# Third parts of Q and K on GpSimd, the down weights rounded during the chunk loop, and VectorE's steps of the head in another order

## The chip, the cores and the metric

One core of one Trainium2 chip runs the whole kernel. The metric is the device time of one execution in microseconds.

## The reference

The input x has 4 batches of 1024 tokens of 128 features. It is normalised without gain, giving xn. The output is x + attention(xn) + ffn(xn). The attention has 16 heads of size 8 with a softmax over all 1024 tokens. The FFN quantises its input, its weights and its hidden values to FP4 in blocks of 16:

```python
scale = maximum(max(abs(xb)) / 6.0, 1e-12)
q = _GRID[searchsorted(_MID, abs(xb / scale))] * sign(xb) * scale
gate = fp4_linear(x, w_gate); y = fp4_linear(x, w_up)
return fp4_linear(silu(gate) * y, w_down)
...
x = x + attn(xn) + ffn(xn)
```

## The kernel before, in words

The kernel has a head, 16 groups and a tail. Five engine programs, one for each of SP (DMA issue), GpSimd, VectorE, ScalarE and TensorE, run in their own written order and meet at semaphores.

**The head** works in 8 chunks of 512 tokens (4 tiles of 128). For a chunk, ScalarE normalises x to `xn` (line 881), TensorE turns it (L1032) and makes Q and K in two PSUM banks and V in a third (`qkv`, L1040 and L1044). Q and K are split into three bf16 parts. ScalarE writes the first part (`first_parts`, L896), VectorE the remainder `qk_r` (`remainders`, L696), ScalarE the second part (`second_part`, L910), VectorE the third (`third_parts`, L704). SP stores the parts of a chunk in 12 DMAs (`store_parts`, L313), 6 behind the third part of Q and 6 behind that of K. It does so for chunks 0 and 1, waits for their landing, loads the stacks of group 0 (`load_stacks`, L319) and then stores chunks 2 to 7. `qk_p` holds two chunks, so the first part of chunk c waits until the stores of chunk c - 2 have landed.

In the same loop VectorE quantises `xn`. `block_scales` (L245 to L251) takes the block maxima, the scale, its reciprocal and a factor just below one. `offset_x` scales (L254), masks the exponent (L258) and makes a rounding offset (L261). `round_x` adds and subtracts the offset (L682, L684). `restore_x` scales back into `xq` (L254). TensorE turns xq (L1052), ScalarE evacuates it (`xq_turned`, L916), TensorE multiplies it with the gate and up weights (`gate_up`, L1060 and L1062), ScalarE takes the SiLU (L922), and VectorE the product, called a gate (L711), four for each chunk. `qkv` of the next chunk stands between the second and the third `gate_up` on TensorE. ScalarE's order in pass c is xq_turned(c), xn_turned(c+1), two SiLU, first_parts(c+1), values(c+1), normalised(c+2), two SiLU, second parts of c+1.

VectorE's order in pass c of `for c in range(-1, CHUNKS)` is third parts of c, scales of c+1, gates 0 and 1 of c, the rounding steps of c+1 with the remainders of c+1 ahead of the restore, gates 2 and 3. The last pass has the block maxima of the first two h units (`h_maxima`, L718) ahead of its gates, and the reciprocals (`h_inverses`, L724) behind them.

**The down weights.** VectorE makes all weight scales at about 10 us and rounds the gate and up weights. The down weights (352 columns) wait: GpSimd scales them when all gates are done (`scale_down`), VectorE masks and offsets them between the fourth and the fifth row maximum (`down_offset`), and GpSimd rounds them (`round_down`, L505, L507, L254). GpSimd otherwise does nothing between the first 15 us and the h scales (L448).

**Row maxima.** For each group and half TensorE computes scores (L1094) into two double banks and VectorE reduces each to maxima (L762), 16 in a half, turns them (L770), and GpSimd splits them into three bf16 rows (L538 to L545), which SP brings into the Q stack. Group 0's first half and half of the second run ahead of the group loop. A group is bound by TensorE and VectorE together; hidden FFN work of GpSimd runs beside it.

Of the kernel before, what the change touches and what calls it, by code (L numbers as in the profile page):

```python
# [5 lines left out]
F32 = mybir.dt.float32  # L6
# [7 lines left out]
P = 128  # L14
# [6 lines left out]
CT = 4  # L21
# [55 lines left out]
def build(nc, x, wqkv, bqk_in, bv_in, wout, bout, wgate, wup, wdown, out):  # L77
# [10 lines left out]
    with ExitStack() as ctx:  # L88
# [82 lines left out]
        zero32 = sb("zero32", [P, 32], F32)  # L171
        mrem = sb("mrem", [P, 2, 32], F32)
# [69 lines left out]
        def block_scales(dve, src, n, scales, at, done):  # L242
# [4 lines left out]
            nc.vector.tensor_scalar(sc, am, 1.0 / 6.0, 1e-12, ALU.mult, ALU.max).then_inc(quant_step, 1)  # L247
# [3 lines left out]
            nc.vector.tensor_scalar(rs, r0, 1.0 - 2.0 ** -23, None, ALU.mult).then_inc(done, 1)  # L251
# [8 lines left out]
        def round_offset(b):  # L260
            return nc.vector.tensor_scalar(b, b, 1.0, 1.5 * 2.0 ** 22, ALU.max, ALU.mult)  # L261

# [156 lines left out]
        def _(pool):  # L419
# [7 lines left out]
            nc.gpsimd.memset(zero32[:, :], 0.0)  # L427
            nc.gpsimd.memset(wout_last[:, :], 0.0)
# [67 lines left out]
            def scale_down():  # L496


                pool.wait_ge(gated, CHUNKS * CT)
                times_scale(nc.gpsimd, w_a[:, down], w_nat[:, down], amax_w[:, 3, downs], FF // BLOCK).then_inc(w_scaled, 1)  # L500
# [63 lines left out]

            for u in range(2):
                scales_h(u)
            scale_down()
            split_h(0)
            round_down()
# [13 lines left out]
        def _(dve):  # L583
# [76 lines left out]
            def scales_x(c):  # L660

                dve.wait_ge(xn_ready, c + 1)

                block_scales(dve, xn[:, c % 2, :], CW // BLOCK, amax, WSTEPS + c * XSTEPS, quant_step)

            xa, xb = q_tmp[:, 0, :], q_tmp[:, 1, :]

            def offset_x(c):

                at = WSTEPS + c * XSTEPS  # L670
                dve.wait_ge(quant_step, at + 4)
                times_scale(nc.vector, xa, xn[:, c % 2, :], amax[:, 3, :], CW // BLOCK).then_inc(quant_step, 1)
                dve.wait_ge(quant_step, at + 5)
                binades(xa, xb).then_inc(quant_step, 1)
                dve.wait_ge(quant_step, at + 6)
# [16 lines left out]
            def remainders(c):  # L692

                for qk in range(2):
                    dve.wait_ge(part1, c * 2 + qk + 1)
                    nc.vector.scalar_tensor_tensor(out=qk_r[:, qk, :], in0=(bank[1], obank)[qk][:, :],  # L696
                                                   scalar=bqk[:, qk:qk + 1], in1=qk_p[:, c % 2, qk, 0, :],
                                                   op0=ALU.add, op1=ALU.subtract).then_inc(rem1, 1)

            def third_parts(c):  # L700

                for qk in range(2):
                    dve.wait_ge(part2, c * 2 + qk + 1)
                    nc.vector.tensor_tensor(qk_p[:, c % 2, qk, 2, :], qk_r[:, qk, :], qk_p[:, c % 2, qk, 1, :],  # L704
# [613 lines left out]
```

## Time and profile before

| | |
|---|---|
| median of 3 runs | 790.25 us (789.3 to 790.9) |
| the profiled execution | 790.49 us, its span 788.7 us |
| mean granted TensorE clock | 0.967 |
| TensorE / VectorE / ScalarE / GpSimd busy | 93% / 92% / 82% / 42% |

The span is what the trace covers, from the first to the last instruction. A row of a timeline gives start and length in us, the engine, the line, what is written from what, the count of merged instructions, and in brackets the idle time ahead of it with what ended it. Neighbouring instructions of an engine overlap in their rows by about 0.1 us, so the distance between starts is what one costs.

### The profile page before, as it was taken

What the parts mean: (1) busy time and instruction counts of PE and PEld (TensorE: products, weight loads), DVE (VectorE), ACT (ScalarE), POOL (GpSimd) and SP (SyncE); (2) the same over time, 40 slices, a digit from 0 to 9 for tenths busy, and PEclk for the clock granted to TensorE, in tenths of its full rate; (3) what the DMA queues carried; (4) which work ended last, traced back from release to release, by engine and by line L of the source; (5) the groups of instructions that cost most, each with busy time, mean ns of one, the idle gap of its engine ahead of it and who ended that gap; (6) DMA issues with size and microseconds to landing.
All of it is one profiled execution on the core that took longest, in us unless ns stands there. A gap on an engine that the chain in (4) does not pass through costs nothing.

```text
span 788.7 us, 16959 instructions
## 1 busy us (share of the span) xinstructions
PE 734.2 (93%) x6721; PEld 239.2 (30%) x6721; DVE 723.2 (92%) x829; ACT 644.6 (82%) x1240; POOL 330.2 (42%) x451
## 2 busy tenths in 40 slices
PE   2788868999999999999999999999999999999997
PEld 1455521222222222222222222222222222222344
DVE  6997989899999999999999999999999999999853
ACT  2775720798989898989898989898989898999983
POOL 2000048254545454545454545454545454545100
PEclk9899985799999999999999999999999999999998
DMA  5255430103030303030303230302032303030331
GB/s 154 80 149 192 142 119 14 31 3 68 6 68 6 68 5 67 7 67 6 68 5 68 58 68 5 69 6 67 6 68 59 68 5 69 5 68 5 83 96 54
DMA packets 52815, 44.37 MB, mean 56 GB/s; under 512 B 20064, under 2 KB 41840, under 8 KB 52736
## 3 DMA queue, kind: packets, MB, share of 16 engines
q1 hardware_dynamic: 52736, 43.29, 22.5%
q8 instruction: 53, 0.87, 0.5%
q14 instruction: 26, 0.21, 0.1%
HBM read 20.14 MB, written 23.09 MB: 55 GB/s over the span
## 4 chain that ended last, share of the span: by engine, by line
PE 58%; DVE 35%; DMA 2%; SPq 2%; ACT 2%; issue 1%; ACTq 0%; DVEq 0%
DVE mx L762 26%; PE obank L1171 23%; PE mxbank L1094 23%; PE bank L1148 3%; PE bank L1130 2%; PE bank L1145 2%; SPq L313 2%; DVE amax_h L718 2%; DMA stacks_dram<-qk_p 1%; PE mxbank L1206 1%; DVE late L696 1%; PE mxbank L1060 1%; DVE stats L587 1%; PE mxbank L1062 1%; DVE amax_h L724 1%
## 5 line engine op out<-in xcount | busy, mean ns | idle before, releaser
L762 DVE TENSOR_REDUCE mx<-mxbank 128x1 f32<-128x1024 f32 x512 | 588.6, 1210 | 24.8 <-PE mxbank L1094 23.6
L960 ACT ACTIVATE probs<-bank 128x512 f32<-128x512 f32 x1013 | 547.1, 598 | 31.5 <-PE bank L1130 23.4
L1094 PE MATMUL mxbank<-kst,qst 48*128 48x512 bf16 x1024 | 319.1, 393 | 18.6 <-DVE mx L762 16.0
L1171 PE MATMUL obank<-probs,v_g 128*32 128x256 f32 (+1 forms) x4000 | 322.4, 397 | 0.0
L1130 PE MATMUL bank<-qst,kst 51*128 51x512 bf16 x1013 | 310.8, 384 | 1.3 <-ACT probs L960 0.8
L1171 PEld LDWEIGHTS obank<-probs,v_g 128*32 128x32 f32 x4000 | 80.6, 108 | 200.3 <-issue 119.3
L1094 PEld LDWEIGHTS mxbank<-kst,qst 48*128 48x128 bf16 x1024 | 57.2, 94 | 226.6 <-DVE mx L762 153.0
L538 POOL TENSOR_TENSOR mrow<-mxT,zero 128x32 bf16<-128x32 f32 x32 | 8.0, 251 | 245.7 <-DVE mxT L770 245.7
L442 POOL TENSOR_SCALAR late<-late 128x704 f32<-128x704 f32 x96 | 72.5, 778 | 2.7
L1130 PEld LDWEIGHTS bank<-qst,kst 51*128 51x128 bf16 x1013 | 59.1, 94 | 23.7 <-ACT probs L960 22.6
L448 POOL TENSOR_SCALAR amax_h<-amax_h 128x44 f32<-128x44 f32 x16 | 5.8, 363 | 91.2 <-DVE amax_h L718 90.0
L1060 PE MATMUL mxbank<-wguT,late 128*128 128x352 f32 x64 | 27.4, 513 | 3.7 <-ACT late L916 3.5
L1148 PE MATMUL bank<-wdT,wguT 128*128 128x128 f32 (+1 forms) x192 | 29.7, 291 | 0.0
L922 ACT ACTIVATE probs<-mxbank 128x352 f32<-128x352 f32 x32 | 14.1, 458 | 18.1 <-PE mxbank L1062 18.0
L1148 PEld LDWEIGHTS bank<-wdT,wguT 128*128 128x128 f32 (+1 forms) x192 | 23.8, 190 | 12.4 <-ACT probs L960 12.4
L466 POOL TENSOR_TENSOR late<-late 128x704 f32<-128x704 f32 x16 | 26.8, 1677 | 1.3
L468 POOL TENSOR_TENSOR late<-late 128x704 f32<-128x704 f32 x16 | 26.9, 1679 | 1.3
L485 POOL TENSOR_TENSOR late<-late 128x704 f32<-128x704 f32 x16 | 26.8, 1678 | 1.3
L483 POOL TENSOR_TENSOR late<-late 128x704 f32<-128x704 f32 x16 | 26.8, 1675 | 1.3
L867 ACT ACTIVATE wdT<-obank 128x128 f32<-128x128 f32 (+1 forms) x3 | 0.6, 274 | 32.0 <-PE obank L1023 32.0
L439 POOL TENSOR_SCALAR late<-late 128x704 f32<-128x704 f32 x32 | 24.7, 773 | 2.4
L1062 PE MATMUL mxbank<-wguT,late 128*128 128x352 f32 x64 | 25.6, 484 | 0.0
(124 smaller groups left out, 513.7 us busy)
## 6 DMA issues: line engine op xcount, KB each, us to landing
stacks_dram<-qk_p SPq DMA_DIRECT2D x96, 128.0 KB
qst<-stacks_dram SPq DMA_DIRECT2D x32, 192.0 KB, 4.1
kst<-stacks_dram SPq DMA_DIRECT2D x32, 192.0 KB, 4.6
o_dram<-o_e SPq DMA_DIRECT2D x15, 256.0 KB, 3.0
o_dram<-o_e SPq DMA_DIRECT2D x15, 224.0 KB, 3.4
x_all<-in_x SPq DMA_DIRECT2D x4, 512.0 KB, 5.6
out_y<-h_all SPq DMA_DIRECT2D x7, 256.0 KB, 3.1
rowmax_dram<-mrow SPq DMA_DIRECT2D x96, 8.0 KB
```

What stands on the lines that cost most here:

```text
L442: return nc.gpsimd.tensor_scalar(t, t, 1.0, by, ALU.mult, ALU.add)
L466: nc.gpsimd.tensor_tensor(h_a, h_a, h_4, ALU.subtract).then_inc(h_step, 1)
L468: nc.gpsimd.tensor_tensor(h_4, h_4, h_2, ALU.subtract).then_inc(h_step, 1)
L483: nc.gpsimd.tensor_tensor(h_2, h_2, h_4, ALU.add).then_inc(h_step, 1)
L762: nc.vector.tensor_reduce(mx[:, half, col:col + 1], mxbank[n % 2][:, :], AX_X, ALU.max).then_inc(max_read, 1)
L960: nc.scalar.activation(probs[:, slot(G, s), order(G, s)[j], :], ring(G, e)[:, :], ACT.Exp, scale=SCALE).then_inc(probs_ready, 1)
L1060: nc.tensor.matmul(mxbank[k % 2][:, 0:FF], xqT[:, c % 2, k * P:(k + 1) * P], wguT[:, 0, 0:FF], start=True, stop=True)
L1062: nc.tensor.matmul(mxbank[k % 2][:, 512:512 + FF], xqT[:, c % 2, k * P:(k + 1) * P], wguT[:, 1, 0:FF], start=True, stop=True).then_inc(gat ...
L1094: m = nc.tensor.matmul(mxbank[n % 2][:, s * 512:(s + 1) * 512], qst[64 * p:64 * p + KROWS, par, half, i, t * P:(t + 1) * P], kst[64 * p:64 ...
L1130: nc.tensor.matmul(ring(G, e)[:, :], kst[64 * p:64 * p + SROWS, par, st // CT, i, st % CT * P:(st % CT + 1) * P], qst[64 * p:64 * p + SROW ...
L1148: m = nc.tensor.matmul(dst[:, 0:P], hqT[0:rows, j * P:(j + 1) * P], wdT[0:rows, j, :], start=(j == 0), stop=(j == 2))
L1171: m = nc.tensor.matmul(obank[32 * k:32 * k + 32, cols], v_g[:, par, i:i + 2, :].rearrange("p a b -> p (a b)"), probs[:, slot(G, s), k, col ...
```

## The change

GpSimd forms the third parts of chunks 0 to 6, VectorE that of chunk 7. GpSimd scales the down weights as soon as the weight scales are there, VectorE masks and offsets them in pass 1 of the chunk loop, and GpSimd rounds them behind the third parts of chunk 1. Gates 0 and 1 no longer stand together: the scaling comes ahead of gate 0, the exponent mask between the two. The last pass stands by itself, with h maxima and reciprocals between its gates. The two immediate-operand steps of `block_scales` read their constants from two small tiles, which GpSimd fills.

```diff
@@ -169,6 +169,7 @@
         mx = sb("mx", [P, 2, 32], F32)
         mxT = sb("mxT", [P, 2, 32], F32)
         zero32 = sb("zero32", [P, 32], F32)
+        least, below_one = sb("least", [P, 32], F32), sb("below_one", [P, 32], F32)
         mrem = sb("mrem", [P, 2, 32], F32)
         mrow = sb("mrow", [P, 2, MROWS, 32], BF16)
         o_e = sb("o_e", [P, 2, 512], F32)
@@ -239,16 +240,18 @@
 
 
 
-        def block_scales(dve, src, n, scales, at, done):
+        def block_scales(dve, src, n, scales, at):
+
 
             am, sc, r0, rs = (scales[:, i, 0:n] for i in range(4))
             nc.vector.tensor_reduce(am, blocks(src), AX_X, ALU.max, apply_absolute_value=True).then_inc(quant_step, 1)
             dve.wait_ge(quant_step, at + 1)
-            nc.vector.tensor_scalar(sc, am, 1.0 / 6.0, 1e-12, ALU.mult, ALU.max).then_inc(quant_step, 1)
+            nc.vector.scalar_tensor_tensor(out=sc, in0=am, scalar=1.0 / 6.0, in1=least[:, 0:n], op0=ALU.mult,
+                                           op1=ALU.max).then_inc(quant_step, 1)
             dve.wait_ge(quant_step, at + 2)
             nc.vector.reciprocal(r0, sc).then_inc(quant_step, 1)
             dve.wait_ge(quant_step, at + 3)
-            nc.vector.tensor_scalar(rs, r0, 1.0 - 2.0 ** -23, None, ALU.mult).then_inc(done, 1)
+            nc.vector.tensor_tensor(rs, r0, below_one[:, 0:n], ALU.mult).then_inc(quant_step, 1)
 
         def times_scale(engine, dst, src, scale, n):
             return engine.tensor_tensor(blocks(dst), blocks(src), scale.unsqueeze(2).to_broadcast([P, n, BLOCK]), ALU.mult)
@@ -259,6 +262,14 @@
 
         def round_offset(b):
             return nc.vector.tensor_scalar(b, b, 1.0, 1.5 * 2.0 ** 22, ALU.max, ALU.mult)
+
+        def third_parts(engine, queue, c):
+
+
+            for qk in range(2):
+                queue.wait_ge(part2, c * 2 + qk + 1)
+                engine.tensor_tensor(qk_p[:, c % 2, qk, 2, :], qk_r[:, qk, :], qk_p[:, c % 2, qk, 1, :],
+                                     ALU.subtract).then_inc(part3, 1)
 
         def scales_of(u):
             return slice(u % 2 * HB, (u % 2 + 1) * HB)
@@ -425,6 +436,8 @@
             nc.gpsimd.memset(v_all[:, :, :, :, HS:HS + 1], 1.0)
             nc.gpsimd.memset(minus_ones[:, :], -1.0)
             nc.gpsimd.memset(zero32[:, :], 0.0)
+            nc.gpsimd.memset(least[:, :], 1e-12)
+            nc.gpsimd.memset(below_one[:, :], 1.0 - 2.0 ** -23)
             nc.gpsimd.memset(wout_last[:, :], 0.0)
             nc.gpsimd.memset(mx[:, :, :], 0.0).then_inc(init_ok, 1)
 
@@ -495,8 +508,7 @@
 
             def scale_down():
 
-
-                pool.wait_ge(gated, CHUNKS * CT)
+                pool.wait_ge(quant_step, 4)
                 times_scale(nc.gpsimd, w_a[:, down], w_nat[:, down], amax_w[:, 3, downs], FF // BLOCK).then_inc(w_scaled, 1)
 
             def round_down():
@@ -562,11 +574,15 @@
                 if G + 2 < GROUPS:
                     split_h(G + 2)
 
+
+            scale_down()
+            for c in range(CHUNKS - 1):
+                third_parts(nc.gpsimd, pool, c)
+                if c == 1:
+                    round_down()
             for u in range(2):
                 scales_h(u)
-            scale_down()
             split_h(0)
-            round_down()
             pool.wait_ge(vg_zero, 1)
             pool.wait_ge(v_ready, CHUNKS)
             group_values(0, 0)
@@ -660,19 +676,23 @@
             def scales_x(c):
 
                 dve.wait_ge(xn_ready, c + 1)
-
-                block_scales(dve, xn[:, c % 2, :], CW // BLOCK, amax, WSTEPS + c * XSTEPS, quant_step)
+                block_scales(dve, xn[:, c % 2, :], CW // BLOCK, amax, WSTEPS + c * XSTEPS)
 
             xa, xb = q_tmp[:, 0, :], q_tmp[:, 1, :]
 
+            def scaled_x(c):
+
+                dve.wait_ge(quant_step, WSTEPS + c * XSTEPS + 4)
+                times_scale(nc.vector, xa, xn[:, c % 2, :], amax[:, 3, :], CW // BLOCK).then_inc(quant_step, 1)
+
+            def binades_x(c):
+
+                dve.wait_ge(quant_step, WSTEPS + c * XSTEPS + 5)
+                binades(xa, xb).then_inc(quant_step, 1)
+
             def offset_x(c):
 
-                at = WSTEPS + c * XSTEPS
-                dve.wait_ge(quant_step, at + 4)
-                times_scale(nc.vector, xa, xn[:, c % 2, :], amax[:, 3, :], CW // BLOCK).then_inc(quant_step, 1)
-                dve.wait_ge(quant_step, at + 5)
-                binades(xa, xb).then_inc(quant_step, 1)
-                dve.wait_ge(quant_step, at + 6)
+                dve.wait_ge(quant_step, WSTEPS + c * XSTEPS + 6)
                 round_offset(xb).then_inc(quant_step, 1)
 
             def round_x(c):
@@ -693,16 +713,11 @@
 
                 for qk in range(2):
                     dve.wait_ge(part1, c * 2 + qk + 1)
+
+                    wait(dve, part3, (c - 1) * 2 + qk + 1)
                     nc.vector.scalar_tensor_tensor(out=qk_r[:, qk, :], in0=(bank[1], obank)[qk][:, :],
                                                    scalar=bqk[:, qk:qk + 1], in1=qk_p[:, c % 2, qk, 0, :],
                                                    op0=ALU.add, op1=ALU.subtract).then_inc(rem1, 1)
-
-            def third_parts(c):
-
-                for qk in range(2):
-                    dve.wait_ge(part2, c * 2 + qk + 1)
-                    nc.vector.tensor_tensor(qk_p[:, c % 2, qk, 2, :], qk_r[:, qk, :], qk_p[:, c % 2, qk, 1, :],
-                                            ALU.subtract).then_inc(part3, 1)
 
             def gate(c, k):
 
@@ -725,25 +740,24 @@
 
             dve.wait_ge(b_in, 64)
             dve.wait_ge(init_ok, 1)
-            for c in range(-1, CHUNKS):
-                if c >= 0:
-                    third_parts(c)
-                if c + 1 < CHUNKS:
-                    scales_x(c + 1)
-                if c == CHUNKS - 1:
-                    for u in range(2):
-                        h_maxima(u)
+
+            for c in range(-1, CHUNKS - 1):
+                scales_x(c + 1)
+                scaled_x(c + 1)
                 if c == 0:
                     inverse_deviations(later, 1)
                 if c >= 0:
                     gate(c, 0)
+                binades_x(c + 1)
+                if c == 1:
+                    down_offset()
+                if c >= 0:
                     gate(c, 1)
-                if c + 1 < CHUNKS:
-                    offset_x(c + 1)
-                    round_x(c + 1)
-                    if c >= 0:
-                        remainders(c + 1)
-                    restore_x(c + 1)
+                offset_x(c + 1)
+                round_x(c + 1)
+                if c >= 0:
+                    remainders(c + 1)
+                restore_x(c + 1)
                 if c == -1:
                     remainders(0)
                     dve.wait_ge(x_in[1], 48)
@@ -753,6 +767,17 @@
                 else:
                     gate(c, 2)
                     gate(c, 3)
+
+
+            third_parts(nc.vector, dve, CHUNKS - 1)
+            gate(CHUNKS - 1, 0)
+            h_maxima(0)
+            gate(CHUNKS - 1, 1)
+            h_maxima(1)
+            gate(CHUNKS - 1, 2)
+            for u in range(2):
+                h_inverses(u)
+            gate(CHUNKS - 1, 3)
 
             def maxima(G, half, lo, hi):
 
@@ -791,11 +816,7 @@
                     turn_maxima(G + 1, 0)
                     maxima(G + 1, 1, 0, 2 * (LEAD - BT))
 
-            for u in range(2):
-                h_inverses(u)
-            maxima(0, 0, 0, 4)
-            down_offset()
-            maxima(0, 0, 4, 16)
+            maxima(0, 0, 0, 16)
             turn_maxima(0, 0)
 
             dve.wait_ge(bias_psum, 1)
```

## Rows read from the trace of the kernel before

**Rows 1.** The chain that ended last, its shares of the span by engine.

```profile
PE 58%; DVE 35%; DMA 2%; SPq 2%; ACT 2%; issue 1%; ACTq 0%; DVEq 0%
```

**Rows 2.** The chain in order of time, 0 to 150 us: start, length, what.

```profile
46.32 4.35 DMA stacks_dram<-qk_p
...
109.43 4.46 DVE mx L762 x4
113.89 1.31 DVE probs L258
115.23 1.71 DVE probs L261
116.94 14.03 DVE mx L762 x12
```

**Rows 3.** Timeline of TensorE, 0 to 150 us.

```profile
49.25 0.86 PE L1060 MATMUL mxbank<-wguT,late 128*128 128x352 f32 x2 [0.25 <-ACT late L916]
...
59.23 0.86 PE L1060 MATMUL mxbank<-wguT,late 128*128 128x352 f32 x2 [0.25 <-ACT late L916]
...
70.68 1.28 PE L1060 MATMUL mxbank<-wguT,late 128*128 128x352 f32 x2 [1.57 <-ACT late L916]
...
82.35 0.86 PE L1060 MATMUL mxbank<-wguT,late 128*128 128x352 f32 x2 [0.25 <-ACT late L916]
...
105.15 0.83 PE L1060 MATMUL mxbank<-wguT,late 128*128 128x352 f32 x2 [0.20 <-DVE h_all L711]
```

**Rows 4.** Timeline of VectorE, chunks 0 to 3.

```profile
31.50 0.18 DVE L614 SCALAR_TENSOR_TENSOR rstd<-rstd,varE 128x24 f32<-128x24 f32 x1
...
38.66 1.28 DVE L704 TENSOR_TENSOR qk_p<-late,qk_p 128x512 bf16<-128x512 f32 x2
...
43.60 0.43 DVE L258 TENSOR_SCALAR probs<-probs 128x512 int32<-128x512 int32 x1
...
52.42 0.52 DVE L711 TENSOR_TENSOR h_all<-probs,mxbank 128x352 f32<-128x352 f32 x1 [0.66 <-ACT probs L922]
```

**Rows 5.** Timeline of ScalarE, chunks 1, 3 and 4.

```profile
36.65 1.29 ACT L910 ACTIVATE qk_p<-late 128x512 bf16<-128x512 f32 x2 [0.49 <-DVE late L696]
...
52.78 0.69 ACT L896 ACTIVATE qk_p<-bank,bqk_sb 128x512 bf16<-128x512 f32 x1 [0.40 <-PE bank L1040]
...
56.56 0.80 ACT L922 ACTIVATE probs<-mxbank 128x352 f32<-128x352 f32 x2
57.26 1.14 ACT L910 ACTIVATE qk_p<-late 128x512 bf16<-128x512 f32 x2
58.58 0.60 ACT L916 ACTIVATE late<-bank 128x512 f32<-128x512 f32 x1 [0.18 <-PE bank L1052]
...
65.13 0.69 ACT L896 ACTIVATE qk_p<-bank,bqk_sb 128x512 bf16<-128x512 f32 x1 [2.76 <-DMA stacks_dram<-qk_p]
...
68.30 0.81 ACT L922 ACTIVATE probs<-mxbank 128x352 f32<-128x352 f32 x2
...
70.03 0.60 ACT L916 ACTIVATE late<-bank 128x512 f32<-128x512 f32 x1
```

**Rows 6.** Timeline of GpSimd.

```profile
13.45 0.87 POOL L436 COPY bv_b<-bv_c 128x128 f32<-128x128 f32 x1 [7.65 <-DMA bout_b<-in_bout]
...
113.33 1.67 POOL L466 TENSOR_TENSOR late<-late 128x704 f32<-128x704 f32 x1
...
117.02 0.92 POOL L505 TENSOR_TENSOR probs<-probs 128x352 f32<-128x352 f32 x1 [0.28 <-DVE probs L261]
...
131.29 0.25 POOL L538 TENSOR_TENSOR mrow<-mxT,zero 128x32 bf16<-128x32 f32 x1 [1.43 <-DVE mxT L770]
```

**Rows 7.** Stretches of 1 us: busy time by engine, granted clock, DMA share, GB/s.

```profile
71.00:72.00 1.00, 1.00 (x3) 0.58 (x2) 0.93 (x3) 0.11 (x1) 0.00 (x0) 0.50 0.54 192
```

**Rows 8.** Timeline of VectorE, weights and last pass.

```profile
13.20 0.96 DVE L646 TENSOR_TENSOR probs<-probs 128x768 f32<-128x768 f32 x1
...
108.72 0.71 DVE L724 RECIPROCAL amax_h<-amax_h 128x44 f32<-128x44 f32 x2
```

## The prediction

> **What bounds the kernel now.** I read the chain of waits by engine first: TensorE holds 58% and VectorE 35% of it [rows 1]. A look at the later groups showed them full and alike, and the diff leaves them alone, so the question is only when they begin. The chain in order of time [rows 2] answers for the head. It runs through the stores of the Q and K parts (one wait for their landing takes 4.35 us), later through VectorE's quantisation steps, and from 109.43 through row maxima, interrupted at 113.89 by the two steps of the down weights: from there to 116.94 is 3.05 us in which no maximum is taken.
>
> The head's chunk loop has a period of 59.23 - 49.25 = 9.98 us by TensorE's gate matmul [rows 3]. In it VectorE forms the third parts (two starts 0.60 us apart, 1.28 in all) and waits 0.66 us for the SiLU of the second gate [rows 4]. So it has 9.98 - 0.66 = 9.32 us of work. ScalarE's order is the other thing to see [rows 5]: two SiLU, two second parts, then the evacuation of the turned xq, which waited only 0.18 us for TensorE. In chunk 4, where nothing held it, it started 70.03 - 68.30 = 1.73 us after the first of those SiLU.
>
> **The change part by part.**
>
> *Third parts to GpSimd.* VectorE loses 2 x 0.60 = 1.20 us in each of seven passes; the eighth stays on it. GpSimd needs longer. The trace has no such instruction (512 columns, fp32 and bf16 in, bf16 out). The nearest are 0.92 us for 352 columns and 1.67 for 704 [rows 6]; the line between them gives 0.92 + 160 x (0.75 / 352) = 1.26 us, my value, with 0.92 and 1.67 as ends. GpSimd has nothing else there, 2.5 us in a period is cheap.
>
> *What a pass gains.* VectorE would need 9.32 - 1.20 = 8.12 us, and with gates between dependent rounding steps a little less. That is not the new period. The evacuation of xq stands behind the second parts on ScalarE: SiLU at 56.56, so it can start at 56.56 + 1.73 = 58.29 rather than 58.58. The loop gate matmul, SiLU, values, normalisation, SiLU, second parts, evacuation, gate matmul then closes in 9.98 - 0.29 = 9.69 us. Each pass gives 0.29, and VectorE gets about 1.5 us of slack.
>
> *The first half of the head is not bound by this.* ScalarE's first part of chunk 4 started at 65.13 after 2.76 us of waiting for the stores of chunk 2 [rows 5]. SP issues those behind the stores of chunk 1, their landing (4.35), four loads of stacks, and its own twelve issues with their landing [rows 2]. That queue starts when the third part of Q of chunk 1 is formed: before at 38.66 + 0.68 = 39.34 (first of the pair, [rows 4]). Shorter passes ahead of 65.13 only lengthen the wait; what counts is that instant. ScalarE's second part of chunk 1 waited 0.49 us for VectorE [rows 5]. Now VectorE has dropped the third parts of chunk 0 (1.20) and is there in time: the second part starts at 36.16, is done near 36.8, and GpSimd is through at about 38.1. So the queue starts 1.25 us earlier, **1.25 us** gained. Ends: 1.6 with 0.92 us on GpSimd, 0.8 with 1.67.
>
> *Chunks 4 to 7.* Three passes at 0.29: **0.87 us**. TensorE idles ahead of 70.68 in either case and its granted clock is 0.50 at 71 to 72 [rows 7], the lower level, 1.2 GHz; that pass took 82.35 - 70.68 = 11.67, so 1.69 us more than 9.98, and I keep that. The later stores do not bind: third part to landing is 50.67 - 39.34 = 11.3 us. With TensorE's matmul at 49.25 as zero, the next third part of Q is ready at 57.26 + 0.57 (half the pair) + 1.26 = 59.1, so +9.8, and the first part that needs its buffer comes two periods of 9.69 after 52.78, at +22.9. That leaves 1.8 us.
>
> *Last pass.* The maxima of h stand between the gates, where VectorE waits; the first gate is no longer late, so the 0.20 us that TensorE waited for it go [rows 3]. The two reciprocals (0.71 us in their row, of which 0.62 go before the next instruction starts) [rows 8] move ahead of the last gate into a wait like the 0.66 above. GpSimd must have given their scales by then, which it does in one short instruction each, as its queue holds only third parts that ended before. Together **0.82 us**; ends 0.3 and 1.1.
>
> *Down weights.* Their scaling moves to the first 15 us, behind one short copy on GpSimd. Their two VectorE steps move into pass 1 and their three GpSimd steps behind the third parts of chunk 1. The 3.05 us between the maxima go: **3.05 us**. In pass 1 the two steps should cost at most 2 x 0.43 us (that is the row for 512 columns [rows 4], they have 352), half of it in the wait ahead of the second gate. The rest is covered twice, by VectorE's 1.5 us of slack and by the wait at 65.13. Even 3 us lost here would be covered by that wait up to about 3 us, so I put zero; if the cover were gone it would be 0.4 to 2.
>
> *Scales from memory.* A small two-input form took 0.18 us [rows 4] and nothing smaller stands in these places: zero, and at most some hundredths either way. *Two small memsets* on GpSimd at 3.5 us, some tenths at most, hidden behind the inputs' transfer. *The added wait* of the remainders for the third part of the chunk before: GpSimd finishes nearly 5 us ahead of it, zero.
>
> *After 131 us.* GpSimd stood idle 1.43 us before it split the first maxima [rows 6] and now has 3 us less to do there, so it stays ahead; the queue of SP behind it moves with it. Everything later shifts as a whole.
>
> **Port.** GpSimd's copy at 13.45 took 0.87 us where VectorE's two-input sum ran from 13.20 to 14.16 [rows 6, 8], and it ended 0.16 after that. VectorE's two down weight steps took 1.31 and 1.71 us of the chain beside GpSimd's 1.67 us subtractions [rows 2, 6]: each engine has stood behind the other. The Trainium skill, SBUF — State Buffer, section Who interferes with whom, says that a VectorE instruction with two SBUF inputs contends with a GpSimd one that reads SBUF, and that the later blocks fully; by this rule, which the copy's row bears out, the scales from constants in memory free nothing, since they read two SBUF inputs themselves. What it would make of the time is rival A, which is priced from rows.
>
> **The sum.** 1.25 + 0.87 + 0.82 + 3.05 = 5.99 us. The profiled execution took 790.49 us (span 788.7, 1.8 around it), 0.24 above the median of 790.25. So 784.5 against its own time and 784.3 against the median; I say 784.4.
>
> **The rivals.**
>
> *A, the engines hold each other.* The third part of Q of chunk 1 loses one VectorE instruction of 0.69 us to a lock, and the small scale steps stand behind GpSimd's 1.26 us instructions often enough to eat the slack, so that the passes stay at 9.98. Gain 5.99 - 0.69 - 0.87 = 4.4, time 786.1. For it: the rows under Port. Against: by my order GpSimd has finished before VectorE reaches the masking and offset steps, and 1.26 lost fits in 1.5 of slack.
>
> *B, VectorE was the whole bound.* Then a pass falls to about 8.8 us, which TensorE's own work there allows (8.8 with its idle taken out), and chunks 4 to 7 give 3 x 1.18 = 3.5 in place of 0.87: 781.8. Against it stand the second parts ahead of the evacuation on ScalarE.
>
> *C, slower: TensorE's clock.* Passes with another idle pattern could each begin at the lower level, as the one at 70.68 did. The price is 1.69 us for each such pass. Six others could be hit; with four, 6.8 us, the gain is used up, and all six give 784.4 + 10.1 = 794.5. It decides at four. Against it: the level stayed at 1.0 in the other steady passes with 1.0 us idle plus 0.25, and I expect about 1.1 us in one piece.
>
> *D, the groups do not follow.* If the first group waited for something that the head's maxima do not set, the head's gain would be lost from 131 on, at the worst all: 790.3. Against it: the chain passes through maxima up to there [rows 2].
>
> **How the numbers follow.** Forecast 0.66, A 0.17, B 0.08, C 0.04, D 0.05. A measurement of this kernel can tell 0.2%, 1.6 us, from no change. Forecast, A and B, and part of D, are faster: 0.93. The rest of D is the same, 0.03; C is slower, 0.04. The bounds of the terms give 0.8 + 0.3 + 3.05 = 4.2 with nothing from the passes, and 1.6 + 1.1 + 0.9 + 3.05 = 6.7 at the other end. With A, part of the way to B, one fall of the clock more or less (1.69) and 0.8 us of spread between runs, 782.4 to 787.2.
>
> **What would show it.** Third part rows on GpSimd near 1.26 us each, the first of chunk 1 done at about 38.1. Gate matmuls 9.7 apart; ScalarE's wait for stores about 3 us rather than 2.76, ending near 63.9. The row maxima from about 106.5, sixteen without a gap at 1.12 to 1.17 us, and their transpose near 125. Wrong would be: gate matmuls 8.8 or 10 us apart, GpSimd rows far over 1.67 us, granted clock near 0.5 in more than one pass after 40 us, or masking and offset rows of pass 1 over 1 us that push the next gate matmul.

## The result and the profile after

The changed kernel takes 782.8 us (median of 4, 781.9 to 784.0), the one before 789.8 (median of 4); the ratio is 0.9916, with an interval of 0.9900 to 0.9933. The forecast was 784.4, in a range of 782.4 to 787.2. The profiled execution took 782.9, its span is 781.1 us. The medians differ by 7.0 us here; in the next batch of runs, 788.9 before against 783.2, they differ by 5.7.

The same places of the two traces show where the 7.6 us of span went:

| place | before | after | gained in this stretch |
|---|---|---|---|
| ScalarE's first part of chunk 4 | 65.13 | 64.38 | 0.75 |
| gate matmul of pass 5 | 82.35 | 79.62 | 1.98 |
| gate matmul of pass 7 | 102.31 | 99.00 | 0.58 |
| first row maximum | 109.35 | 105.23 | 0.81 |
| transpose of the first maxima | 131.00 | 123.97 | 2.91 |
| end | 788.7 | 781.1 | 0.57 |

TensorE's timeline after, with the gate matmuls that answer to [rows 3]:

```profile
38.24 0.86 PE L1081 MATMUL mxbank<-wguT,late 128*128 128x352 f32 x2 [0.25 <-ACT late L937]
...
48.85 0.86 PE L1081 MATMUL mxbank<-wguT,late 128*128 128x352 f32 x2 [0.25 <-ACT late L937]
...
58.55 0.86 PE L1081 MATMUL mxbank<-wguT,late 128*128 128x352 f32 x2 [1.15 <-ACT late L937]
...
69.93 0.86 PE L1081 MATMUL mxbank<-wguT,late 128*128 128x352 f32 x2 [1.57 <-ACT late L937]
...
79.62 0.86 PE L1081 MATMUL mxbank<-wguT,late 128*128 128x352 f32 x2 [1.15 <-ACT late L937]
...
99.00 0.86 PE L1081 MATMUL mxbank<-wguT,late 128*128 128x352 f32 x2 [1.58 <-ACT late L937]
```

Read the distances. Pass 1 is 10.61 us, passes 2 and 5 are 9.69 or 9.70, and pass 4, which was 11.67, is 9.69 as well. Its stretch of 71 to 72 us, which answers to [rows 7], stands at full clock:

```profile
71.00:72.00 1.00, 1.00 (x5) 0.68 (x4) 0.97 (x3) 0.47 (x1) 0.22 (x1) 1.00 0.47 142
```

So of the 1.98 us above, 0.29 is the shorter pass and 1.69 is a fall of the granted clock that did not come in this execution.

ScalarE after [rows 5]: the second parts of chunk 1, the first part of chunk 4, and in pass 4 the SiLU and, 1.74 us behind it and without a wait, the evacuation.

```profile
36.56 1.14 ACT L931 ACTIVATE qk_p<-late 128x512 bf16<-128x512 f32 x2
...
64.38 0.69 ACT L917 ACTIVATE qk_p<-bank,bqk_sb 128x512 bf16<-128x512 f32 x1 [2.70 <-DMA stacks_dram<-qk_p]
...
77.24 0.80 ACT L943 ACTIVATE probs<-mxbank 128x352 f32<-128x352 f32 x2
...
78.98 0.59 ACT L937 ACTIVATE late<-bank 128x512 f32<-128x512 f32 x1
```

GpSimd after [rows 6]: third parts, the first step of rounding the down weights, the split of the maxima.

```profile
37.26 2.28 POOL L271 TENSOR_TENSOR qk_p<-late,qk_p 128x512 bf16<-128x512 f32 x2 [9.71 <-ACT qk_p L931]
41.80 0.94 POOL L517 TENSOR_TENSOR probs<-probs 128x352 f32<-128x352 f32 x1 [2.25 <-DVE probs L264]
...
78.64 2.27 POOL L271 TENSOR_TENSOR qk_p<-late,qk_p 128x512 bf16<-128x512 f32 x2 [7.42 <-ACT qk_p L931]
...
124.26 0.25 POOL L550 TENSOR_TENSOR mrow<-mxT,zero 128x32 bf16<-128x32 f32 x1 [2.67 <-DVE mxT L795]
```

Two third parts take 2.27 us, the first of chunk 1 1.17 us on the chain (37.26 to 38.43), where 1.26 was forecast. Ahead of the split GpSimd now idles 2.67 us instead of 1.43.

VectorE after [rows 4, 8]: a steady pass beside GpSimd's third parts, pass 1 with the down weights, and the maxima.

```profile
40.66 0.67 DVE L261 TENSOR_SCALAR probs<-probs 128x512 int32<-128x512 int32 x2
...
42.06 0.95 DVE L264 TENSOR_SCALAR probs<-probs 128x512 f32<-128x512 f32 x1
43.05 1.30 DVE L702 TENSOR_TENSOR probs<-probs 128x512 f32<-128x512 f32 x1
44.38 1.16 DVE L704 TENSOR_TENSOR probs<-probs 128x512 f32<-128x512 f32 x1
...
79.30 0.54 DVE L249 SCALAR_TENSOR_TENSOR amax<-amax,least 128x32 f32<-128x32 f32 x1
...
80.26 0.69 DVE L254 TENSOR_TENSOR amax<-amax,below_one 128x32 f32<-128x32 f32 x1
...
82.79 0.52 DVE L726 TENSOR_TENSOR h_all<-probs,mxbank 128x352 f32<-128x352 f32 x1 [0.33 <-ACT probs L943]
...
105.23 18.70 DVE L787 TENSOR_REDUCE mx<-mxbank 128x1 f32<-128x1024 f32 x16
```

The small scale steps of 0.19 us take 0.54 and 0.69 beside a third part. Behind GpSimd's rounding the offset step takes 0.95 in place of 0.42, the two sums 1.30 and 1.16 in place of 0.69. The sixteen maxima are one row.

### The profile page after: what moved, and what is told of

Read it like the earlier page. It is cut to its first block, busy times and chain, and to the rows that moved or that the text cites. A ratio compares the mean times of both kernels' runs of the same rounds, so it can differ in the third digit from the quotient of the medians.

```text
span 781.1 us, 16975 instructions
## 1 busy us (share of the span) xinstructions
PE 731.4 (94%) x6721; PEld 239.0 (31%) x6721; DVE 718.8 (92%) x815; ACT 644.1 (82%) x1240; POOL 347.9 (45%) x467
## 4 chain that ended last, share of the span: by engine, by line
PE 61%; DVE 29%; SPq 3%; ACT 3%; DMA 2%; issue 2%; POOL 0%; ACTq 0%; DVEq 0%; POOLq 0%
DVE mx L787 26%; PE obank L1192 23%; PE mxbank L1115 23%; PE bank L1169 3%; PE bank L1151 2%; PE bank L1166 2%; SPq L324 2%; DVE amax_h L733 1%; PE mxbank L1081 1%; DMA stacks_dram<-qk_p 1%; PE mxbank L1083 1%; PE mxbank L1227 1%; ACT late L902 1%; PE bank L1061 1%; PE obank L1061 1%
## 5 line engine op out<-in xcount | busy, mean ns | idle before, releaser
L271 POOL TENSOR_TENSOR qk_p<-late,qk_p 128x512 bf16<-128x512 f32 x14 | 16.3, 1183 | 53.3 <-ACT qk_p L931 53.3
L1081 PE MATMUL mxbank<-wguT,late 128*128 128x352 f32 x64 | 26.4, 495 | 7.1 <-ACT late L937 7.1
L541 POOL COPY v_g<-v_all 128x288 f32<-128x288 f32 x16 | 7.3, 454 | 41.9 <-PE obank L1192 41.9
L536 POOL TENSOR_TENSOR x_all<-x_all,ffn 128x256 f32<-128x256 f32 x16 | 11.6, 725 | 31.0 <-ACT ffn L992 31.0
```

Source lines behind the costliest of these rows:

```text
L1081: nc.tensor.matmul(mxbank[k % 2][:, 0:FF], xqT[:, c % 2, k * P:(k + 1) * P], wguT[:, 0, 0:FF], start=True, stop=True)
```

## The experiments

All times are medians; "after" below is 782.8 and, in the first batch of experiments, 783.2. I compare kernels by the places of the table in their profiles rather than by their medians, because one kernel's executions spread over 2 to 3 us, which is wider than most terms. The runs came in three batches, and the kernel before had medians of 788.9, 790.3 and 789.4 in them, so medians of two batches can differ by 1 us for no reason of the kernel.

**Both kernels again.** The changed kernel, unaltered:

> The changed kernel once more, unaltered. The profile of before had TensorE at a granted clock of 0.50 in pass 4 (from 70.68, 1.69 us longer than the others), that of after had 1.00 there, although TensorE's idle stretches ahead of it are nearly alike (1.07 and 1.57 us before, 1.00 and 1.57 after). Theory M, the fall is marginal and differs from one execution to the next: then this profile, or the one of before, may show the other case, and the spread between executions is about 1.7 us. Rival R, the new order removes the fall: this profile again has no fall in pass 4. Both: about 782.8 us, turned maxima at about 124 us, or 125.7 with a fall.

It took 783.2 us (782.2 to 784.2), the kernel before in the same batch 788.9 (17 executions, 788.3 to 791.0), ratio 0.9923 (0.9909 to 0.9936). This profile has a fall of the clock, but in pass 1: gate matmuls at 38.38 and 49.95, 11.57 apart. ScalarE then waited 1.51 us for the stores in place of 2.70, passes 4 and on began within 0.1 us of those of after (69.84), and the maxima were turned at the same 123.97. A fall in pass 1 is free as long as the store queue holds chunk 4 anyway. Two more things are to be read in this profile. GpSimd's first third part of chunk 1 took 1.55 us (36.47 to 38.02) in place of 1.17, beside a two-input step of VectorE:

```profile
36.47 2.65 POOL L271 TENSOR_TENSOR qk_p<-late,qk_p 128x512 bf16<-128x512 f32 x2 [10.20 <-ACT qk_p L931]
```

```profile
36.31 0.68 DVE L257 TENSOR_TENSOR late<-probs,amax 128x512 f32<-128x512 f32 x1
```

And from the turned maxima to the end it is 781.6 - 123.97 = 657.6 us, against 788.7 - 131.00 = 657.7 in the kernel before and 657.1 in the first profile of after. So the last 0.57 us of the table come and go between executions of the changed kernel, and are not shown to be a gain of the change. Then the kernel before:

> The kernel before once more, unaltered, for a second profile. Its 20 executions so far fall into 15 from 788.3 to 789.8 and 5 from 790.4 to 791.0. Theory M (the fall of the clock in pass 4 comes and goes): this profile, if its time is of the lower lot, has gate matmuls 9.98 apart in pass 4 in place of 11.67. Rival: pass 4 always falls, and the two lots differ elsewhere.

This one execution took 788.9. TensorE's timeline and granted clock:

```profile
39.11 1.54 PE L1060 MATMUL mxbank<-wguT,late 128*128 128x352 f32 x2 [0.25 <-ACT late L916]
...
50.77 0.86 PE L1060 MATMUL mxbank<-wguT,late 128*128 128x352 f32 x2 [0.25 <-ACT late L916]
...
70.73 0.86 PE L1060 MATMUL mxbank<-wguT,late 128*128 128x352 f32 x2 [0.25 <-ACT late L916]
...
80.71 0.86 PE L1060 MATMUL mxbank<-wguT,late 128*128 128x352 f32 x2 [0.25 <-ACT late L916]
```

```profile
40.00:41.00 1.00, 1.00 (x3) 0.52 (x2) 0.90 (x3) 0.00 (x0) 0.00 (x0) 0.50 0.26 51
...
71.00:72.00 1.00, 1.00 (x4) 0.60 (x4) 0.99 (x2) 0.17 (x1) 0.00 (x0) 1.00 0.54 189
```

Here pass 1 took 11.66 us at the lower clock and pass 4 only 9.98 at the full one; the maxima were turned at 129.35 in place of 131.00. So theory M holds: the profile of before on which the prediction rests was one of the executions with the fall in the place where it costs. Against this second profile the change gains 129.35 - 123.97 = 5.4 us by the maxima. How often the costly fall comes is not settled.

**The third parts alone.**

```diff
@@ kernel before
+            for c in range(CHUNKS - 1):
+                third_parts_pool(c)
             for u in range(2):
                 scales_h(u)
...
+                    wait(dve, part3, (c - 1) * 2 + qk + 1)
...
-                if c >= 0:
+                if c == CHUNKS - 1:
                     third_parts(c)
```

> The kernel before with the third parts of chunks 0 to 6 on GpSimd and nothing else. Theory (ScalarE's order and the store queue set the passes): 0.75 us from the queue and 0.87 from three passes, gate matmuls 9.69 us apart from chunk 4 on, so 788.2, or 786.5 if pass 4 shows no fall of the clock. Rival (VectorE was the bound, B of the prediction): passes of 8.8 us, 785 or less. Rival A (the engines hold each other): passes stay at 9.98 and immediate-operand scale steps wait behind GpSimd's 1.17 us instructions, 789 to 790.

787.8 us, 1.1 less than before, ratio 0.9984 (0.9975 to 0.9993). None of the three theories had the reason. From pass 2 on the passes stayed at 9.98:

```profile
70.58 0.86 PE L1070 MATMUL mxbank<-wguT,late 128*128 128x352 f32 x2 [0.25 <-ACT late L926]
...
80.56 0.86 PE L1070 MATMUL mxbank<-wguT,late 128*128 128x352 f32 x2 [0.25 <-ACT late L926]
```

```profile
80.66 0.95 DVE L247 TENSOR_SCALAR amax<-amax 128x32 f32<-128x32 f32 x1
...
82.55 0.52 DVE L721 TENSOR_TENSOR h_all<-probs,mxbank 128x352 f32<-128x352 f32 x1 [0.34 <-ACT probs L932]
83.73 0.52 DVE L721 TENSOR_TENSOR h_all<-probs,mxbank 128x352 f32<-128x352 f32 x1 [0.66 <-ACT probs L932]
...
88.47 0.68 DVE L254 TENSOR_TENSOR late<-probs,amax 128x512 f32<-128x512 f32 x1
```

VectorE has lost the third parts and now waits 0.34 us for the first gate and still 0.66 for the second. The loop of a pass is to be read here: the second gate at 83.73, then all seven steps behind it up to the restore at 88.47, then turn, evacuation, gate matmul, SiLU. The third parts never stood in it. This fits neither the prediction nor B. For A the passes fit and the reason does not: the first scale step takes 0.95 us, but in idle time.

Where the 1.1 us come from is not shown. This profile, which like the second one of before has its fall of the clock in pass 1, has its maxima turned at 129.21 against 129.35, 0.14 earlier. Its pass 0 can't be taken for a rule either: the execution was 1.1 late at the first part of chunk 0 (18.54 against 17.44), and there a statistics step, 0.19 us before, took 1.19 beside GpSimd's third parts:

```profile
26.28 2.27 POOL L569 TENSOR_TENSOR qk_p<-late,qk_p 128x512 bf16<-128x512 f32 x2 [11.15 <-ACT qk_p L920]
```

```profile
27.42 1.19 DVE L605 TENSOR_TENSOR mv<-stats 128x24 f32<-128x24 f32 x1
```

**The order without GpSimd's third parts.** This tests what took its place.

```diff
@@ changed kernel
             for c in range(-1, CHUNKS - 1):
+                if c >= 0:
+                    third_parts(nc.vector, dve, c)
                 scales_x(c + 1)
...
-            for c in range(CHUNKS - 1):
-                third_parts(nc.gpsimd, pool, c)
-                if c == 1:
-                    round_down()
+            round_down()
```

> The changed kernel with the third parts of all chunks back on VectorE at the head of its pass; the order of gates and rounding steps stays new, the down weights are still rounded in pass 1. Theory O (formed after the run with the third parts alone, whose passes stayed at 9.98): a pass is the loop gate matmul, SiLU, second gate, VectorE's steps behind it, turn, evacuation; the new order takes two steps from behind the second gate, and the third parts ran beside the loop. Then passes are 9.7 here too and the time is within 0.6 us of 783.2. Rival P (the prediction's step: GpSimd's part makes the pass shorter): passes are back at 9.98, the sum 784.3 or more.

Passes are 9.69 with the third parts on VectorE, theory O:

```profile
71.59 0.86 PE L1080 MATMUL mxbank<-wguT,late 128*128 128x352 f32 x2 [1.15 <-ACT late L936]
...
81.28 0.86 PE L1080 MATMUL mxbank<-wguT,late 128*128 128x352 f32 x2 [1.14 <-ACT late L936]
```

```profile
80.25 1.29 DVE L271 TENSOR_TENSOR qk_p<-late,qk_p 128x512 bf16<-128x512 f32 x2
...
84.44 0.52 DVE L723 TENSOR_TENSOR h_all<-probs,mxbank 128x352 f32<-128x352 f32 x1
```

The order alone gives the shorter passes. The time was 784.6 all the same, 1.4 to 1.8 above after (another batch; the intervals of the ratios overlap): the gate matmul of chunk 1 came at 39.75 in place of 38.24, and ScalarE's first part of chunk 4 at 65.66 in place of 64.38. In pass 0 VectorE is the bound, behind the statistics, and there the third parts of chunk 0 cost their length. Pass 1, where VectorE also has the down weights' steps, is longer too, 11.83 us against 10.61:

```profile
39.75 0.86 PE L1080 MATMUL mxbank<-wguT,late 128*128 128x352 f32 x2 [0.25 <-ACT late L936]
...
51.58 1.48 PE L1080 MATMUL mxbank<-wguT,late 128*128 128x352 f32 x2
```

From its gate matmul to VectorE's restore it is 49.05 - 39.75 = 9.30 us, against 46.78 - 38.24 = 8.54 after: 0.76 us are VectorE's, and the rest came with a fall of the clock at 49 to 52 us, behind the restore.

**The same with the stacks late.**

> The third parts back on VectorE as in the earlier run, and SP's loads of the first stacks behind chunk 3's stores, so that the store queue does not hold chunk 4. Theory: what GpSimd's share is worth lies in pass 0, where VectorE is the bound and the gate matmul of chunk 1 came 1.3 us later without it; so this is 1.3 us longer than the stacks alone late, 783.3. Rival: the share acts through the store queue alone, then it is within 0.3 us of 782.0.

783.6 us, 1.6 longer than the stacks alone late (below, in another batch; the intervals of the ratios overlap), gate matmul of chunk 1 at 39.78 against 38.26. So in the new order GpSimd's share is worth what it takes off pass 0 and, beside the down weights, pass 1, through the queue or without it. What it takes off pass 0 in the old order is open: 38.98 with the third parts alone moved against 39.11 and 39.27, but with the late step of 1.19 us in it. In this profile pass 1 also had a fall of the clock (11.88 us), so I do not take the 2.5 us between the two at the maxima for it.

**The loads of the first stacks behind chunk 3's stores.**

```diff
-            for half in range(2):
-                store_parts(0, half)
-            for half in range(2):
-                sp.wait_ge(parts_out[half], 2 * NPAIR * 16)
-            load_stacks(0, 0)
-            for b in range(1, B):
+            for b in range(B):
                 for half in range(2):
                     store_parts(b, half)
+                if b == 1:
+                    for half in range(2):
+                        sp.wait_ge(parts_out[half], 2 * NPAIR * 16)
+                    load_stacks(0, 0)
```

> The changed kernel with SP's loads of the first stacks moved from ahead of chunk 2's stores to behind chunk 3's. Theory (the store queue holds ScalarE's first part of chunk 4, which waited 2.70 us): the wait goes, the gate matmuls of chunks 3 and 4 stand 9.7 apart instead of 11.4, 1.7 us shorter (781.1), and pass 4 can show no fall of the clock. Rival: the loads only move the queue's delay to a later chunk or to the first row maxima, and the time stays within 0.5 us of 782.8.

782.0 us (781.4 to 783.1), 1.2 below after in the same batch, with 1.7 expected. The gate matmuls are even through chunk 4, where after had 58.55 and 69.93, and one short wait for stores comes later:

```profile
58.79 0.86 PE L1080 MATMUL mxbank<-wguT,late 128*128 128x352 f32 x2 [1.15 <-ACT late L936]
...
68.48 0.86 PE L1080 MATMUL mxbank<-wguT,late 128*128 128x352 f32 x2 [1.14 <-ACT late L936]
```

```profile
81.78 0.69 ACT L916 ACTIVATE qk_p<-bank,bqk_sb 128x512 bf16<-128x512 f32 x1 [0.48 <-DMA stacks_dram<-qk_p]
```

The maxima were turned at 122.44, 1.53 earlier. The store queue held chunk 4, as the prediction said.

**ScalarE's order.**

```diff
                 if c + 1 < CHUNKS:
                     xn_turned(c + 1)
+                if c >= 2:
+                    for qk in range(2):
+                        second_part(c, qk)
...
-                if c + 1 < CHUNKS:
+                if c + 1 < 2:
                     for qk in range(2):
                         second_part(c + 1, qk)
```

> The changed kernel with ScalarE's two second parts of chunks 2 to 7 behind the evacuations of the turned xq and xn instead of ahead of them. Theory (ScalarE's order holds the passes at 9.69): passes 2, 3, 5, 6 and so on fall below it, towards TensorE's 8.8, until the stores bind: third part to landing is 11 us, so ScalarE's first parts of chunks 5 to 7 wait some tenths to 1 us, passes average 9.3 and the time falls by some 1.2 us to 782.0. Rival (VectorE or the stores already bind): passes stay at 9.6 or more and the time within 0.4 us of 783.2.

782.4 us. Passes 2 and 5 fell to 9.00 and 8.99 (49.26 to 58.26, 79.29 to 88.28), the others kept to the stores, whose waits grew:

```profile
64.62 0.69 ACT L917 ACTIVATE qk_p<-bank,bqk_sb 128x512 bf16<-128x512 f32 x1 [3.23 <-DMA stacks_dram<-qk_p]
...
72.81 0.69 ACT L917 ACTIVATE qk_p<-bank,bqk_sb 128x512 bf16<-128x512 f32 x1 [0.54 <-DMA stacks_dram<-qk_p]
...
93.89 0.69 ACT L917 ACTIVATE qk_p<-bank,bqk_sb 128x512 bf16<-128x512 f32 x1 [2.47 <-DMA stacks_dram<-qk_p]
```

So ScalarE's order does hold the passes of the changed kernel at 9.69, and the stores come right behind it.

**The constants from memory.**

```diff
-            nc.vector.scalar_tensor_tensor(out=sc, in0=am, scalar=1.0 / 6.0, in1=least[:, 0:n], op0=ALU.mult,
-                                           op1=ALU.max).then_inc(quant_step, 1)
+            nc.vector.tensor_scalar(sc, am, 1.0 / 6.0, 1e-12, ALU.mult, ALU.max).then_inc(quant_step, 1)
...
-            nc.vector.tensor_tensor(rs, r0, below_one[:, 0:n], ALU.mult).then_inc(quant_step, 1)
+            nc.vector.tensor_scalar(rs, r0, 1.0 - 2.0 ** -23, None, ALU.mult).then_inc(quant_step, 1)
```

> The changed kernel with the two scale steps with immediate operands again in place of the constants from memory. Theory: the first of them waits behind GpSimd's third part as the new form does (0.54 us in place of 0.18), all of it in VectorE's slack, passes 9.69, within 0.3 us of 783.2. Rival: the immediate form waits far longer or holds GpSimd off, passes over 9.9, 784.2 or more.

782.5 us, no difference. Both forms wait alike, here the immediate one:

```profile
79.75 0.53 DVE L249 TENSOR_SCALAR amax<-amax 128x32 f32<-128x32 f32 x1
...
80.70 0.69 DVE L253 TENSOR_SCALAR amax<-amax 128x32 f32<-128x32 f32 x1
```

0.53 and 0.69 us against 0.54 and 0.69. The Trainium skill, SBUF — State Buffer, section Who interferes with whom, names both forms as ones that can contend with GpSimd: the VectorE instruction with two SBUF inputs, and `tensor_scalar` where it enters a mode with two ports. These rows agree with it.

**The down weights back between the maxima.**

```diff
             for c in range(CHUNKS - 1):
                 third_parts(nc.gpsimd, pool, c)
-                if c == 1:
-                    round_down()
...
             split_h(0)
+            round_down()
...
-                if c == 1:
-                    down_offset()
...
-            maxima(0, 0, 0, 16)
+            maxima(0, 0, 0, 4)
+            down_offset()
+            maxima(0, 0, 4, 16)
```

> The changed kernel with the down weights' masking and offset back between the fourth and fifth row maximum and GpSimd's rounding back behind the first split of h; their scaling stays early. Theory: 2.9 us longer (785.7), all of it in the maxima, because what pass 1 saves (the 0.9 us by which its gate matmuls are further apart) only lengthens the wait for stores ahead of chunk 4. Rival: the steps were not hidden in pass 1, so taking them out of it gives back 0.9, and the sum is 2.0 us longer (784.8).

784.7 us, 1.5 longer. From the last gate matmul to the turned maxima it is 125.10 - 98.23 = 26.87 us, against 24.97 of after, so 1.90 and not 2.9:

```profile
108.99 0.33 DVE L261 TENSOR_SCALAR probs<-probs 128x352 int32<-128x352 int32 x1
109.36 1.69 DVE L264 TENSOR_SCALAR probs<-probs 128x352 f32<-128x352 f32 x1
110.97 2.34 DVE L784 TENSOR_REDUCE mx<-mxbank 128x1 f32<-128x1024 f32 x2
```

The mask came just ahead of GpSimd's subtraction and took 0.33 us where it took 1.31 before; only the offset was held up (1.69 us). What the two steps cost there hangs on where they meet GpSimd. In pass 1 they cost 10.61 - 9.69 = 0.92 us, as this kernel's gate matmuls at 38.31 and 48.00 show. Its first part of chunk 4 came 0.77 earlier; the second part of chunk 1 had begun 0.61 earlier (36.05 against 36.66 on the chain), ahead of any down weight step. That leaves 0.16 of the 0.92 that may have got through, which is less than two executions of one kernel differ by over this distance (from the second part of chunk 1 to the first of chunk 4 27.8 us in one profile of after, 28.5 in the other).

**The last pass in the old order.**

```diff
-            gate(CHUNKS - 1, 0)
-            h_maxima(0)
-            gate(CHUNKS - 1, 1)
-            h_maxima(1)
-            gate(CHUNKS - 1, 2)
             for u in range(2):
-                h_inverses(u)
-            gate(CHUNKS - 1, 3)
+                h_maxima(u)
+            for k in range(4):
+                gate(CHUNKS - 1, k)
+            for u in range(2):
+                h_inverses(u)
```

> The changed kernel with the last pass in the old order: both maxima of h ahead of the four gates, both reciprocals behind them. Theory: the first gate is late again and the reciprocals stand ahead of the row maxima, so from the last gate matmul to the first row maximum it is 7.04 us in place of 6.23, 0.8 longer, 783.8. Rival: the reciprocals were hidden anyway behind the wait for the first scores, below 0.3 longer.

783.9 us. From the last gate matmul to the first maximum it was 105.60 - 98.75 = 6.85 us, against 6.23: 0.62, the two reciprocals. The first gate was not late this time, so the other 0.20 is not the order of the last pass; the theory's 0.8 was that much too high.

**Gates 0 and 1 side by side.**

```diff
                 if c >= 0:
                     gate(c, 0)
+                if c >= 0:
+                    gate(c, 1)
                 binades_x(c + 1)
                 if c == 1:
                     down_offset()
-                if c >= 0:
-                    gate(c, 1)
```

> The changed kernel with gates 0 and 1 side by side again and the exponent mask (and in pass 1 the down weights' steps) behind them; the scaling stays ahead of both. Theory O (what counts is how much stands behind the second gate, and below 0.29 us saved ScalarE's order takes over): one step of 0.60 out of that loop is enough, passes stay at 9.69, within 0.4 us of 783.0. Rival: the gaps between dependent steps count, passes grow to 9.8 or 9.98, 783.6 or more.

783.7 us, passes from 2 on 9.69, pass 1 12.56 with a fall of the clock in it. The scaling ahead of the first gate is enough; that the mask stands between the gates adds nothing from pass 2 on. Whether it shortened pass 1 is not separated from the fall.

**All together**: stacks late, ScalarE's order, and the down weights in the last pass:

```diff
             third_parts(nc.vector, dve, CHUNKS - 1)
+            down_offset()
...
             for c in range(CHUNKS - 1):
                 third_parts(nc.gpsimd, pool, c)
-                if c == 1:
-                    round_down()
+            round_down()
```

> The changed kernel with what the runs point to: stacks loaded behind chunk 3's stores, second parts of chunks 2 to 7 behind the evacuations, the down weights' steps of VectorE and GpSimd in the last pass, where VectorE waits 1.7 us. Theory: 1.5 from the stacks, 0.9 from pass 1, 0.9 or more from the passes, turned maxima at about 120.5 in place of 124.0, 779.6. Rival: the stores bind again one chunk later and GpSimd's rounding holds the scales of h, 781.5 or more.

783.6 us (782.8 to 785.4), not better than after. Passes 1 and 3 took 8.80 and 8.99, but then the stores set the pace:

```profile
71.86 0.69 ACT L914 ACTIVATE qk_p<-bank,bqk_sb 128x512 bf16<-128x512 f32 x1 [2.50 <-DMA stacks_dram<-qk_p]
...
82.58 0.69 ACT L914 ACTIVATE qk_p<-bank,bqk_sb 128x512 bf16<-128x512 f32 x1 [3.06 <-DMA stacks_dram<-qk_p]
```

With passes short, the stores of chunks 2 to 4 and the stack loads stand in one queue, and the waits (2.50 and 3.06 us) take the gains back; one fall of the clock, 87 to 90 us, follows the second. The last pass hides the down weights' steps no better: from its gate matmul to the first maximum it is 104.53 - 97.57 = 6.96 us, against 6.23. By median the stacks alone late were the fastest (782.0), but the interval of that ratio (0.9898 to 0.9925) overlaps that of the changed kernel (0.9909 to 0.9936), so no version is shown to beat it.

## Why the prediction was right or wrong

*The sum* was 5.99 us. The profiled pair differ by 7.6 in span. 1.69 of this is the fall of the clock in pass 4 of the one profile of before, which the prediction kept in both; without it 5.9 is left. That agreement is in part luck. The four terms of the sum measured 0.75 + 0.87 + 0.81 + 2.91 = 5.34 us; the other 0.57 came behind the maxima, where the sum had nothing, and the second execution of the changed kernel does not show it. No term was larger than forecast.

*GpSimd's price*: 1.26 forecast, 1.17 measured.

*What a pass gains.* The size was right, 0.29 us, and the cause that the text gave was not. It took the third parts off VectorE and let ScalarE's order set the rest. With the third parts alone gone, passes stay at 9.98; with the order alone, they are 9.69. The step that failed is to count a removed instruction as gained from an engine's busy time (9.32 - 1.20 = 8.12 us), where the loop passed VectorE only from the second gate to the restore. What stood behind that gate counted, and the scaling and mask left there; the scaling alone was enough from pass 2 on. ScalarE's order at 9.69 was right, as shown when it was altered.

*The store queue*: 1.25 forecast, 0.75 measured. That it held chunk 4 is shown. ScalarE's second part of chunk 1 began at 36.56 in place of the 36.16 forecast; the execution was 0.39 late at V of chunk 0 already (20.77 against 20.38), ahead of any changed step of the loop. But that is not all of it. In the second execution the second part began at 35.76, earlier than forecast, and chunk 4 still came at 64.28, only 0.85 earlier than before. The queue does not hand on its start whole: from the third part of Q of chunk 1 to the first part of chunk 4 it took 25.79 us before (from 39.34), 25.95 after (from 38.43) and 26.26 in the second execution (from 38.02). The prediction took this distance as fixed. In the second execution one issue of SP took 1.36 us (at 51.51) in place of 0.59; what lengthened it is open.

*Chunks 4 to 7*: 0.87 forecast, 0.87 measured (102.31 - 70.68 - 1.69 against 99.00 - 69.93). The later stores did not bind, as said.

*Last pass*: 0.82 forecast, 0.81 measured, 0.62 of it shown to be the order of the last pass, by its size the reciprocals. The other 0.2 came with the first gate in time, which the loop's new order gives.

*Down weights*: 3.05 forecast, 2.91 measured. Putting the two steps back cost only 1.90, so the other 1.0 hangs on where they meet GpSimd and not on their place alone. The cost in pass 1, 0.92, lay in the given 0.4 to 2 and was hidden by the wait named.

*Rival A*: its mechanism took place, 0.85 us in each pass, but in VectorE's slack: it waits another 0.40 and 0.33 us there. On the store queue it took 0.38 us (1.55 in place of 1.17) in one execution of two, where A had 0.69. *B* is out by the passes. *C*: the price of a fall, 1.69, was right, its direction not; the kernel before had it in pass 4 or 1, the changed one in pass 1 or none, and the change did not set off more. *D* is out; the shift at the maxima reached the end whole. The 0.57 us beyond it came with the first group, where the granted clock was back at full level about 139.9 us, 4.7 after the first exponential, against 149.5, 7.3 after it (its means were 0.56 for 139 to 140 and 0.76 for 149 to 150). In the second execution of the changed kernel it was back only 6.0 after it (a mean of 0.92 for 141 to 142), and the 0.57 did not come; so it comes and goes between executions of one kernel.

## What to carry to other kernels

Before work is taken off a busy engine, follow the loop of the pass through the engines and mark from which wait to which signal it runs over that engine; only what stands between those two counts, and moving a step ahead of the wait can be worth more than giving it away. A queue that holds a later chunk swallows what is gained ahead of it, unless the gain makes the queue start earlier, and hides losses there too. Before a term of half a us or more rests on one profiled execution, take a second profile of the same kernel: here two of them differed by 0.5 us behind the maxima and by up to 1.7 us at them.

## What the runs showed of the hardware

One and the same kernel showed its fall of TensorE's granted clock to 0.50 in pass 4 in one execution and in pass 1 in another, with 1.65 us between their maxima. A GpSimd subtraction of 128x512 with a bf16 input and output took 1.17 us, below the line between 0.92 for 352 and 1.67 for 704 fp32 columns. A VectorE step with an immediate and one with its constant in SBUF waited for GpSimd alike, 0.53 and 0.54 us for a step of 0.19.
